# Cross-attention in units paired on the two row halves of TensorE, with the value products of a pair behind its transposes

## What was changed

In the cross-attentions a unit now has four heads that lie next to each other in one half (64 rows) of a chunk of 128 features, and two units with the two halves form a pair. The keys are copied under four lane masks instead of eight, and a score product runs over 64 rows and 256 columns, the two halves in turn. A function of its own gives TensorE's order: the scores of a pair, the transposes of unit s-3, the output product where one is due, the transposes of s-2, and then the values of s-4 and s-3 together; four transposed units are held instead of two. At the end of a group the next transposes stand behind the values of units 12 and 13, the next queries and keys behind those of 14 and 15. The orders of the other engines are the same (`late` is 0, `n` is 1). The diff, cut:

```diff
@@ unit_heads
-            return [(lanes * (u // 2) + 2 * n + u % 2, u // 2, 0) for n in range(UH)]
+            return [(UH * u + n, u // 2, 64 * (u % 2)) for n in range(UH)]
@@ buffers
+    turned_held = 4 if cross else 2
+    late = 0
...
-        kT = sb("kT", [P, qc, lanes, G, keys] if cross else [P, qc, G, keys])
+        kT = sb("kT", [P, qc, UH, G, keys] if cross else [P, qc, G, keys])
...
-        probsT = sb("probsT", [P, 2, UH, P])
+        probsT = sb("probsT", [P, turned_held, UH, P])
@@ scores
+                if cross:
+                    nc.tensor.matmul(bank[:], core.ident16[:], mask_neg[:, b:b + 1, :].broadcast_to([P, UH, P]), start=True, stop=False)
+                    return
                 heads_here = unit_heads(u)
-                if cross:
-
-                    h, c, _ = heads_here[0]
-                    nc.tensor.matmul(bank[:], core.ident16[:], mask_neg[:, b:b + 1, :].broadcast_to([P, UH, P]), start=True, stop=False)
-                    nc.tensor.matmul(bank[:], qT[:, c, b * P:(b + 1) * P], kT[:, c, u % 2:lanes:2, b, :], start=False, stop=True).then_inc(score_full, 1)
-                    return
...
+            def score_pair(g, s):
+
+                b, u = divmod(s, per_window)
+                scores(g, s)
+                scores(g, s + 1)
+                for n in (0, 2):
+                    for half in range(2):
+                        _, c, row = unit_heads(u + half)[n]
+                        rows = slice(row, row + 64)
+                        mm = nc.tensor.matmul(score[(s + half) % ring][:, n:n + 2, :], qT[rows, c, b * P:(b + 1) * P], kT[rows, c, n:n + 2, b, :],
+                                              start=False, stop=(n == 2))
+                        if n:
+                            mm.then_inc(score_full, 1)
@@ weigh
-                pe.wait_ge(probsT_ready, g * units + s + 1)
+                pe.wait_ge(probsT_ready, g * units + s + (2 if cross else 1))
...
-                    c, odd = divmod(u, 2)
-                    for n, (h, _, _) in enumerate(unit_heads(u)):
-                        mm = nc.tensor.matmul(bank[32 * n:32 * n + 32, c * P:(c + 1) * P], v[:, b, h // 2, 2 * odd:2 * odd + 2, :].rearrange("p a e -> p (a e)"),
-                                              probsT[:, s % 2, n, :], start=(odd == 0), stop=(odd == 1))
+                    nth += 1
+                    c = u // 2
+                    for odd in range(2):
+                        for n in range(4):
+                            mm = nc.tensor.matmul(bank[32 * n:32 * n + 32, c * P:(c + 1) * P], v[:, b, 4 * c + n, 2 * odd:2 * odd + 2, :].rearrange("p a e -> p (a e)"),
+                                                  probsT[:, (s + n // 2) % turned_held, 2 * (n % 2) + odd, :], start=(odd == 0), stop=(odd == 1))
@@ TensorE's order
+            def paired_body(g, more):
+                for s in range(0, units + 4, 2):
+                    if s < units:
+                        score_pair(g, s)
+                    if 0 <= s - 3 < units:
+                        turn_probs(g, s - 3)
+                    if window_at(s, 5) is not None:
+                        out_project(g, window_at(s, 5))
+                    if 0 <= s - 2 < units:
+                        turn_probs(g, s - 2)
+                    if s >= 4:
+                        weigh(g, s - 4)
+                    if more and s == units:
+                        transposes(g + 1)
+                    if more and s == units + 2:
+                        queries(g + 1)
+                        keys_of(g + 1)
+                if more:
+                    values(g + 1, range(G // 2))
+                out_project(g, G - 1)
+                if more:
+                    values(g + 1, range(G // 2, G))
+
             def body(g, more):
+                if cross:
+                    return paired_body(g, more)
@@ masked copies of the keys (ScalarE; VectorE alike)
-                    for n in range(lanes):
+                    for n in range(UH):
                         cp = nc.scalar.activation(kT[:, c, n, :, :], src, ACT.Copy, scale=w["lane"][:, n:n + 1])
@@ copy_probs
-                nc.vector.tensor_copy(probsT[:, s % 2, :, :], pT[:]).then_inc(probsT_ready, 1)
+                nc.vector.tensor_copy(probsT[:, s % turned_held, :, :], pT[:]).then_inc(probsT_ready, 1)
@@ constants
-    c["lane"] = (row[:, None] // 16 == np.arange(8)[None, :]).astype(np.float32)
+    c["lane"] = (row[:, None] // 16 % UH == np.arange(UH)[None, :]).astype(np.float32)
```

More of the change, by code:

```diff
@@ L547, in weigh @@
                         h, _, row = unit_heads(u)[n]
-                        mm = nc.tensor.matmul(bank[row:row + dh, cols[n % 2]], v[:, b, h, :], probsT[:, s % 2, n, :],
+                        mm = nc.tensor.matmul(bank[row:row + dh, cols[n % 2]], v[:, b, h, :], probsT[:, s % turned_held, n, :],
                                               start=True, stop=True)
@@ L657, in body @@
             def body(g, more):
-                for s in range(units + 4):
+                for s in range(units + 4 + late):
                     if s < units:
@@ L662, in body @@
                         inputs(g + 1)
-                    if part_at(s, 4) is not None:
-                        copy_outputs(g, *part_at(s, 4))
+                    if part_at(s, 4 + late) is not None:
+                        copy_outputs(g, *part_at(s, 4 + late))
                     if more and s == units + 1:
@@ L786, in copy_probs @@
                 dve.wait_ge(pT_full, g * units + s + 1)
-                nc.vector.tensor_copy(probsT[:, s % 2, :, :], pT[:]).then_inc(probsT_ready, 1)
+                nc.vector.tensor_copy(probsT[:, s % turned_held, :, :], pT[:]).then_inc(probsT_ready, 1)
             def invert_sums(g, s):
+                n = 1
                 b = s // per_window
-                dve.wait_ge(probs_ready, (g * units + s + 1) * UH)
-                if s >= held:
-                    dve.wait_ge(normed, g * units + s - held + 1)
+                dve.wait_ge(probs_ready, (g * units + s + n) * UH)
+                if s + n - 1 >= held:
+                    dve.wait_ge(normed, g * units + s + n - held)
+                at = slice(s % held, s % held + n)
                 if cross and pair_mask:
-                    nc.vector.reciprocal(rsum[:, s % held, :], rsum[:, s % held, :]).then_inc(recip_ready, 1)
-                    dve.wait_ge(recip_ready, g * units + s + 1)
-                    nc.vector.tensor_scalar(rinv[:, s % held, :], rsum[:, s % held, :], keep[:, b:b + 1], None, ALU.mult).then_inc(rinv_ready, 1)
+                    nc.vector.reciprocal(rsum[:, at, :], rsum[:, at, :]).then_inc(recip_ready, n)
+                    dve.wait_ge(recip_ready, g * units + s + n)
+                    nc.vector.tensor_scalar(rinv[:, at, :], rsum[:, at, :], keep[:, b:b + 1], None, ALU.mult).then_inc(rinv_ready, n)
                     return
-                nc.vector.reciprocal(rinv[:, s % held, :], rsum[:, s % held, :]).then_inc(rinv_ready, 1)
+                nc.vector.reciprocal(rinv[:, at, :], rsum[:, at, :]).then_inc(rinv_ready, n)
             def copy_memory(g, b):
@@ L833, in body @@
                         maxima(g, s)
-                    if window_at(s, 6) is not None:
-                        residual(g, window_at(s, 6))
+                    if window_at(s, 6 + late) is not None:
+                        residual(g, window_at(s, 6 + late))
                     if more and s == units - 2:
@@ L1639, in program @@
         l0a, l0x, l0f, l1a, l1x, l1m = (Loads(core, n) for n in ("l0a", "l0x", "l0f", "l1a", "l1x", "l1m"))
-        lane = core.sb("lane", [P, 8], F32)
+        lane = core.sb("lane", [P, UH], F32)
         l0x.add(lane[:], d["lane"])
```

## What the kernel has to compute

```python
def _L0_xattn_ref(values, keys, query, mask, Wv, Wk, Wq, Wo, bo):
    v = (values @ Wv.T).reshape(n, -1, H, D)
    k = (keys @ Wk.T).reshape(n, -1, H, D)
    q = (query @ Wq.T).reshape(n, q_len, H, D)
    energy = jnp.einsum('nqhd,nkhd->nhqk', q, k) / jnp.sqrt(jnp.float32(D))
    energy = jnp.where(mask == 0, jnp.float32(-1e+20), energy)
    attn = jax.nn.softmax(energy, axis=-1)
    out = jnp.einsum('nhqk,nkhd->nqhd', attn, v).reshape(n, q_len, E)
    return out @ Wo.T + bo
...
x = x + _L0_xattn_ref(ctx_1024, ctx_1024, _layernorm(x, axis=-1), mask_Bx1x1xS2_if1, ...)
x = x + _L1_xattn_ref(_layernorm(x, axis=-1), ctx_1024, ctx_1024, mask_BxSxS2_bf0, ...)
```

## Baseline

| | before |
|---|---|
| median of 3 runs | 2929.87 us |
| the profiled execution: its time, its span | 2926.21 us, 2924.4 us |
| busy share of TensorE, VectorE, ScalarE, GpSimd | 88%, 53%, 43%, 30% |
| stretch 436 to 872 us (l0x): TensorE, VectorE, ScalarE busy | 391.38, 278.06, 263.88 us |
| stretch 1895 to 2320 us (l1x): TensorE, VectorE, ScalarE busy | 370.17, 290.66, 244.01 us |
| first scores of one l0x group to those of the next | 617.59 to 672.02 us |
| maximum of one l0x unit (VectorE L783), mean | 689 ns |
| value products of one l0x unit (TensorE L542, eight instructions) | 0.43 us |

### Profiler output for the unedited kernel

How to read it: one execution, slowest core, us unless ns; L and a number is a source line. 1 busy time by engine, 2 the same in 40 slices (tenths; PEclk the granted TensorE clock), 3 DMA queues, 4 the chain that set the end, 5 groups by cost and what they waited for, 6 DMA issues and landing times. The chain is left out here.

```text
span 2924.4 us, 53328 instructions
## 1 busy us (share of the span) xinstructions
PE 2587.2 (88%) x17322; PEld 1891.0 (65%) x17323; DVE 1551.6 (53%) x3325; ACT 1258.8 (43%) x4594; POOL 865.3 (30%) x862
## 2 busy tenths in 40 slices
PE   5988878899888997999999999878988967999998
PEld 3555555454447785677766777644444436999998
DVE  5565656666664333454455445556777774333332
ACT  2343435655653322433343334346656653333332
POOL 2343432432432321221122112232332302333333
PEclk8989899999999998999999999989999987999999
DMA  4000000000000001000000000040000034777775
GB/s 170 0 0 0 0 12 22 11 11 22 11 1 1 0 0 33 1 0 0 0 0 0 0 0 0 1 150 16 8 8 16 0 118 141 199 198 198 199 198 147
DMA packets 75390, 138.30 MB, mean 47 GB/s; under 512 B 18657, under 2 KB 49249, under 8 KB 74817
## 3 DMA queue, kind: packets, MB, share of 16 engines
q1 hardware_dynamic: 59520, 110.22, 11.3%
q0 software_dynamic: 15808, 27.30, 5.0%
HBM read 119.55 MB, written 17.96 MB: 47 GB/s over the span
## 5 line engine op out<-in xcount | busy, mean ns | idle before, releaser
L648 ACT ACTIVATE l1a_probs<-l1a_score,l1a_negmax 128x144 f32<-128x144 f32 x512 | 187.1, 383 | 336.0 <-DVE l1a_negmax L783 336.0
L1536 PE MATMUL tile_h<-tile_rowsT,x_res 128*128 128x128 f32 x2272 | 267.2, 276 | 1.3 <-DVE tile_rowsT L1584 1.3
L1536 PEld LDWEIGHTS tile_h<-tile_rowsT,x_res 128*128 128x128 f32 x2272 | 261.5, 193 | 1.9 <-issue 1.9
L400 POOL TENSOR_TENSOR l1x_probs<-l1x_probs,l1x_rinv 128x512 f32<-128x512 f32 x128 | 133.1, 1040 | 301.5 <-DVE l1x_rinv L797 301.5
L648 ACT ACTIVATE l1x_probs<-l1x_score,l1x_negmax 128x128 f32<-128x128 f32 x512 | 180.5, 375 | 93.2 <-DVE l1x_negmax L783 93.2
L1573 ACT ACTIVATE tile_hid_high<-tile_h 128x512 fp32r<-128x512 f32 x142 | 84.9, 598 | 314.0 <-PE tile_h L1536 314.0
L648 ACT ACTIVATE l0x_probs<-l0x_score,l0x_negmax 128x128 f32<-128x128 f32 x512 | 180.5, 375 | 90.1 <-DVE l0x_negmax L783 89.9
L398 POOL TENSOR_TENSOR l1a_mem_probs<-l1a_probs,l1a_rinv 128x64 f32<-128x64 f32 x128 | 37.4, 292 | 612.5 <-DVE l1a_rinv L799 612.2
L400 POOL TENSOR_TENSOR l0x_probs<-l0x_probs,l0x_rinv 128x512 f32<-128x512 f32 x128 | 132.3, 1039 | 280.1 <-DVE l0x_rinv L799 280.1
L1505 POOL DMA_INDIRECT out<-tile_res,moe_put x71 | 113.0, 1592 | 268.4 <-DVE tile_res L1604 265.4
L1549 PE MATMUL tile_y<-moe_w_high,tile_hid_high 128*128 x568 | 165.0, 290 | 0.0
(11 more groups left out here) (314 smaller groups left out, 7030.0 us busy)
## 6 DMA issues: line engine op xcount, KB each, us to landing
x_res<-in_moe_w SPq DMA_DIRECT2D x71, 1024.0 KB, 5.2
moe_w<-in_moe_w POOLq DMA_DIRECT2D x8, 1024.0 KB, 16.8
l0x_ctx<-in_ctx SPq DMA_DIRECT2D x8, 512.0 KB, 3.9
l1x_ctx<-in_ctx SPq DMA_DIRECT2D x8, 512.0 KB, 3.8
out<-x_res SPq DMA_DIRECT2D x1, 4096.0 KB, 13.7
moe_table<-route_xn SPq DMA_DIRECT2D x1, 4096.0 KB, 15.5
x_res<-in_x SPq DMA_DIRECT2D x1, 3584.0 KB, 16.6
l0x_mask_words<-in_key_mask SPq DMA_DIRECT2D x8, 256.0 KB, 4.0
```

The lines of the kernel that those rows point to most:

```text
L400: nc.gpsimd.tensor_tensor(own, own, by.broadcast_to([P, UH, P]), ALU.mult).then_inc(normed, 1)
L648: nc.scalar.activation(probs[:, s % held, n, :], score[s % ring][:, n, 0:keys], ACT.Exp, bias=negmax[:, s % held, n:n + 1], accum_out=rsum ...
L1536: mm = nc.tensor.matmul(h_ps[half][:, f * P:(f + 1) * P], w1[:, k % 2, c, at:at + P], rowsT[:, k % 2, c, :], start=(c == 0), stop=(c == DC ...
```

## A guess before measuring

TensorE was taken as nearly full between group boundaries and waiting there for key copies on VectorE and ScalarE. Earlier first scores -37 us, shorter pairs -35 and group ends +50 summed to -22 us: 2908 us, range 2870 to 2945.

## Timing with the edit

The kernel now needs 2.3% more time.

The changed kernel takes 2996.08 us, the median of 4 runs (2992.61 to 2997.47), against 2929.44 us for the kernel before: a ratio of 1.0226, 95% interval 1.0209 to 1.0244, so 67 us slower. The profiled execution took 2995.33 us, its span 2993.5 us.

A forecast was written before the change was run, and what follows sets the result against it.

The forecast's parts named there:

- The end of a group costs 3.5 us more, by two copies in sequence: End of a group: last two transposes and copies run in sequence before the next queries; +3.5 us in 14 groups, +50 us.
- Pairs 0.4 us shorter than half a window, -2.2 us a group: Between group boundaries: a pair takes 4.3 us (second stage 4.55) against 4.75 for half a window; -35 us in all.
- The chain: A pair's path from scores through maximum, reciprocal, copy, semaphore and transposes to values: 4.3 us, 4.55 in the second stage.
- First scores 2.3 us earlier by half the key copies: Group boundary: four of eight masked key copies go on each of VectorE and ScalarE; 2.3 us in 16 groups, -37 us.
- The row halves overlap: Score products: neighbours on opposite row halves overlap, so a pair's scores fall from 1.72 to about 1.07 us.
- The rival named: VectorE chain 0.5 us longer per pair, or less overlap, over seven pairs of 16 groups: +56 us, 2964 us; slower given 0.22.

## Review

### Why the prediction was wrong

The forecast was 2908 us, 22 us faster; measured were 2996.08 us, 67 us slower. The main cause is the end of each group of 16 units. The new order puts the next group's queries behind the transposes and values of the last two units, and these wait for VectorE's copies of the transposed probabilities: 2.53 us for that of unit 14 and 0.78 us for that of unit 15 without work for TensorE in a group of the first cross-attention stage, after another 2.23 us for that of unit 11. The granted clock then falls from 2.4 to 1.2 GHz, and query products that took 604 ns on average took 861. With the waits filled by transposes whose result nobody reads, at the same order, the kernel took 2942.66 us: 53 of the 67 us go with the clock. With the queries moved ahead of these two units it took 2925.39 us, and with only VectorE's copy of unit 14 moved ahead of its context copies 2930.40 us, both level with the kernel before.

The two remedies overlap, so their gains must not be added. Moving the queries took 71 us off the changed kernel as it stood, but 35 us where the waits were filled (2942.66 against 2907.90 us). That the kernel with both remedies comes out at the forecast 2908 us is chance, as it has neither the order nor the work that was forecast.

- **The end of a group costs 3.5 us more, by two copies in sequence: right at the full clock.** With the waits filled, the way from the scores of unit 14 to the next keys was 3.5 us longer than before in the first stage (18.97 against 15.50) and 3.2 us in the second. In the changed kernel itself it was 6.3 and 5.9 us longer, the clock included.
- **No term for the clock: the step that failed most.** The sum priced idle TensorE time at its own length. In the two cross-attention stages the changed kernel spent 163 us at the lower clock, the one before 17 us, the one with filled waits 17 us. The Trainium skill, "TensorE: Matmul & The Clock Gate", Part 1, says that the gate is throttled by default and that activity releases it; the trace agrees, with a granted clock of 1.00 before the idle stretch, 0.56 and 0.62 behind it, and 1.00 again in the stretch of the key products.
- **Pairs 0.4 us shorter than half a window, -2.2 us a group: mis-sized.** The chain was right: a pair took 4.33 us in the first stage (forecast 4.3) and 4.6 in the second (4.55), with the output product hidden. The other side of the difference, what two units took before, was wrong. It came from one window of 9.5 us, which held an extra wait of 0.46 us; from unit 6 to unit 14 the kernel before took 18.34 us, 4.59 a pair (4.68 in the second stage), and its first four units went at 1.07 us each. In the kernel with filled waits the gain from the first scores to unit 14 was 0.4 us a group in the first stage (0.8 in the five of seven groups without a stretch at the lower clock) and 0.05 us in the second: 3.6 us in 16 groups instead of the 35 forecast.
- **First scores 2.3 us earlier by half the key copies: right in kind, 1.74 us.** From the keys to the next scores a group took 7.75 us instead of 9.49; the copies end earlier, but TensorE's own values and output product now fill this time.
- **The row halves overlap: right.** The scores of a pair took 1.07 us, as forecast, and with the masks 1.60 us on TensorE, where two units took 2.14. No run shows that this buys time: with the paired scores in the old order of transposes and values the kernel took 2927.71 us, 1.0002 of the one before (0.9993 to 1.0012). But there the values of a unit took 0.63 us instead of 0.43, and TensorE waited for VectorE's copies, so what the scores alone are worth stays open.
- **The rival named** was a longer chain per pair, or less overlap of the halves, at 2964 us. The time came out on its side and beyond it, but not by that: pair and overlap were as forecast.

The account closes: -22 us forecast, +53 for the clock, +31 for the pairs, +9 for the boundaries (0.56 us in 16 groups) and -3 for the end of a group (46 us in 14 groups instead of 50), all but the clock read in the kernel with filled waits, is +68 us, against 67 measured.

### What to carry to other kernels

Price idle TensorE time twice: by its length, and by the products behind it that run at half the clock; here the longer end of a group cost 46 us by its length and the lower clock 53 us more. Before a step is put behind a copy, look at what stands ahead of that copy in the copying engine's queue at that point of the loop, above all at its end. A gain over the loop before is taken over the whole loop, not from one window of it.

### What the runs showed of the hardware that was not expected

Work that computes nothing made the kernel faster: up to 55 additional 128-column transposes in each group took 53 us off; the granted clock of the two cross-attention stages was 0.99 with them and 0.92 and 0.90 without. The idle stretches ahead of its fall were short: 2.5 us in a group of the first stage, with short bursts and waits of under 2.3 us around it. With the queries ahead, the longest wait in the first stage was 2.2 us, and seven of its eight groups showed the lower clock as well; filling there was worth 17 us (2925.39 to 2907.90).
